# A decoder of two layers: recurrence and mixer reordered, weights loaded in slices, mask made by VectorE

## The chip, the cores and the metric

One core of a Trainium2 chip runs the whole kernel. The metric is the device time of one execution in microseconds, lower is better.

## The reference, cut to what matters

128 sequences of 64 tokens with width 128 (8192 rows, 64 tiles of 128 rows, two sequences a tile) go through six sublayers, each with a residual and a layer norm: causal self attention, cross attention to ctx, a mixture of 8 experts (2 a token), a memory, a mixer over ctx and a second mixture of experts (1 a token). The change touches the first, fourth and fifth. The memory is a recurrence over the 64 tokens of a sequence:

```
v_pred = k_t @ M
surprise = norm(v_t - v_pred)
M = layernorm_of_whole_matrix(M + eta * surprise * outer(k_t, v_t))
out = x + (q @ M) @ Wout.T
```

The mixer computes `gelu(x @ ctx.T) @ ctx` for each sequence. In cross attention keys with mask 0 get minus infinity.

## The kernel before, in words

The stages run one after another, each a block in which the engines have their own instruction lists and meet by semaphores. Within a block all engines go through the tiles by the same skewed loop (`skewed`, `half_way`): in step i each engine does a fixed list of operations for tiles i-4 to i+8, and the order of that list is the schedule. A tile index `t = i + 3` means that the operation runs three steps ahead. SP is a queue that only issues DMAs, in program order, waiting where the code says so.

**Self attention** (`attention` with `fill`). Before its loop SP waits for the zeros that it will later write into the buffers of the experts. In step 0 it loads the mask four times (L342). GpSimd's list of a step has the residual's bias (L391), the normalised output (L399), the expanded keys of tile i+3 (L407), the root of the variance (L419) and the output with the next bias (L434). In steps 4 to 7 GpSimd also turns a quarter of the integer mask into 0 or -1e30 in bf16 (L427); VectorE waits for all four after its loop, ahead of the end of the block.

**Recurrence** (`memory_recurrence`). The state matrix of a sequence is never formed: the 128 partitions hold the 128 sequences, and the state is a row of coefficients over the tokens so far. `g` holds three tables of products by pair of tokens: k.k (KK), v.v (VV) and weighted k.k (PP). In step t VectorE (one list, no loop at run time) gets the fresh coefficient from ScalarE's root (L1653), makes h2 (L1715), appends the coefficient to the state (L1717), moves the offset (L1719), forms the weights cv for GpSimd (L1724) and the product `row` of state and keys (L1727), sums up GpSimd's partial products of the last step (L1730), reduces `row` with the sums to h (L1733) and with the values to kv (L1739), forms `past` (L1737), mm_kept (L1744), z (L1749), the reciprocal of ScalarE's sigma (L1751), quad (L1753), mm (L1754), u (L1757), the scaled state (L1759), r2c, which ScalarE's next root waits for (L1761), and cross2 (L1763). GpSimd multiplies the keys of all later tokens by cv (L1636, up to 1024 elements a partition) and adds the halves (L1641).

**Memory read and mixer** (`memory_and_mixer`). The step's lists, with the line and the tile's distance:
- TensorE: a filler product (L1898), the gate product of tile i-3 (L1907, which waits for ScalarE's copy yt), the output product of i+3 (L1913), h of i+1 (L1919), m of i+5 (L1927), mix of i (L1934), read of i+4 (L1941), filler, the transposes of c and of xm for i+2 (L1952, L1953), that of y for i-2 (L1959).
- ScalarE: logits of i-3 (L1982), GELU of i+1 (L1990), mem of i+5 (L1997), read of i+4 (L2004), the copy xct of both transposes of i+2 (L2010), yt of i-2 (L2016).
- VectorE: residual of i+3 (L2036), norms of i+2 and i-1 (L2059), second residual of i, then statistics of tiles i+3 and i in pairs: bn_stats (L2045), bn_aggr (L2049), epsilon (L2054). Between these it pulls instructions of the routing of the first half of the tokens, from step 35 on.
- GpSimd: the kc product of i+6 (L1862) and two roots (L1870); from step 43 one indirect DMA a step that scatters a tile of tokens to its experts (L863).
- SP: in step 4 the packed weights of the second experts, 4112 KB in one DMA (L1821), and their b2 (L1822); every fourth step the store of y (L1828), x for eight tiles ahead (L1834) and c for four tiles ahead (L1840).

The weights' room also holds `g` during the recurrence, so they can't be loaded before it ends. After the mixer's loop VectorE routes the second half, and the second experts run.

The last instructions of VectorE's part of `attention`:

```
            if not f:
                skewed(dve, step, 4, 3, peeled=8)
                dve.wait_ge(fill["mask_made"], 4)
```

## Time and profile before

| | |
|---|---|
| runs shown | 1854.99, 1858.02, 1859.0 us; median 1858.02 |
| profiled execution | 1852.98 us, span 1851.2 us |
| busy | PE 1318.1, VectorE 1316.2, GpSimd 1107.5, ScalarE 1101.1 us |
| mean granted clock of TensorE | 0.872 |
| instructions | 59518 |

A timeline row gives the start and the length of an instruction in microseconds from the span's start, the engine (PE TensorE, PEld its weight loads, DVE VectorE, ACT ScalarE, POOL GpSimd, SPq the issuing queue), the line in the kernel, the operation, what it writes and reads, and in brackets how long the engine was idle before it and which instruction ended that. "x2" is two instructions in a row, merged. The length is not the rate: an engine starts the next independent instruction before the last has ended. In a row of waits stand the waiting instruction, the releasing one, the microseconds in total, the number of waits and the longest. Engines that are idle elsewhere than on the path cost nothing, so the shares of the whole span say little here.

### The profile page before, as it was taken

What the parts mean: (1) busy time and instruction counts of PE and PEld (TensorE: products, weight loads), DVE (VectorE), ACT (ScalarE), POOL (GpSimd) and SP (SyncE); (2) the same over time, 40 slices, a digit from 0 to 9 for tenths busy, and PEclk for the clock granted to TensorE, in tenths of its full rate; (3) what the DMA queues carried; (4) which work ended last, traced back from release to release, by engine and by line L of the source; (5) the groups of instructions that cost most, each with busy time, mean ns of one, the idle gap of its engine ahead of it and who ended that gap; (6) DMA issues with size and microseconds to landing.
All of it is one profiled execution on the core that took longest, in us unless ns stands there. A gap on an engine that the chain in (4) does not pass through costs nothing. (4 is left out here: it accounts for less than half of the span.)

```text
span 1851.2 us, 59518 instructions
## 1 busy us (share of the span) xinstructions
PE 1318.1 (71%) x18195; PEld 1068.4 (58%) x18196; DVE 1316.2 (71%) x4876; ACT 1101.1 (59%) x3183; POOL 1107.5 (60%) x1567
## 2 busy tenths in 40 slices
PE   6799997799979948999830999700002887859991
PEld 4577675577767737999730677500001675649991
DVE  5699998589999964444625666488886677655675
ACT  4577775588867736777632555455454565536674
POOL 3877777233336866777772444248973454877663
PEclk9999999799999978999975999855555999979995
DMA  2344444322213313333525354400000422222344
GB/s 80 86 109 114 109 113 104 118 57 59 57 48 77 87 56 87 91 98 109 153 90 162 67 108 95 80 1 1 1 1 23 162 73 64 79 70 85 90 119 121
DMA packets 208125, 152.80 MB, mean 83 GB/s; under 512 B 27120, under 2 KB 195440, under 8 KB 207600
## 3 DMA queue, kind: packets, MB, share of 16 engines
q1 hardware_dynamic: 194664, 123.56, 25.9%
q0 software_dynamic: 13312, 27.49, 4.5%
q8 instruction: 65, 1.06, 0.3%
q14 instruction: 84, 0.69, 0.1%
HBM read 76.24 MB, written 65.14 MB: 76 GB/s over the span
## 5 line engine op out<-in xcount | busy, mean ns | idle before, releaser
L1115 POOL DMA_INDIRECT expert_outputs<-ffn_run_y_all,ffn_run_ids x224 | 218.0, 973 | 87.1 <-issue 47.3
L1145 PE MATMUL ffn_run_up_ps<-ffn_run_xt,ffn_run_w_now 128*128 128x128 f32 x1792 | 248.4, 283 | 25.7 <-ACT ffn_run_w_now L1182 13.4
L1145 PEld LDWEIGHTS ffn_run_up_ps<-ffn_run_xt,ffn_run_w_now 128*128 128x128 f32 x1792 | 223.6, 196 | 38.2 <-ACT ffn_run_xt L1181 26.3
L863 POOL DMA_INDIRECT tokens_by_expert<-ffn_x_all,ffn_dest x192 | 190.2, 991 | 53.2 <-issue 49.8
L1154 PE MATMUL ffn_run_y_ps<-ffn_weights,ffn_run_h 128*128 x1216 | 173.2, 276 | 0.7 <-DVE ffn_run_y_all L1290 0.5
L1891 PE MATMUL mixer_m_ps<-mixer_mine,mem_state_coef 128*64 128x64 f32 x4 | 0.5, 334 | 228.0 <-DVE mixer_off_in L2028 228.0
L1154 PEld LDWEIGHTS ffn_run_y_ps<-ffn_weights,ffn_run_h 128*128 128x128 f32 x1216 | 154.6, 193 | 1.1 <-issue 1.1
L407 POOL TENSOR_TENSOR cross_k_ex<-cross_kt,k_pack 128x256 f32<-128x256 f32 x128 | 77.1, 621 | 124.2 <-ACT cross_kt L618 124.2
L1182 ACT COPY ffn_run_w_now<-ffn_weights 128x512 f32 x224 | 139.5, 623 | 0.1
L1636 POOL TENSOR_TENSOR recur_prod<-ffn_weights,recur_cv 128x124 f32<-128x124 f32 (+46 forms) x62 | 95.2, 1535 | 68.3 <-DVE recur_cv L1724 66.1
L1891 PEld LDWEIGHTS mixer_m_ps<-mixer_mine,mem_state_coef 128*64 128x64 f32 x4 | 0.3, 205 | 228.1 <-DVE mixer_ones L2026 228.1
L1273 DVE TENSOR_TENSOR ffn_run_h<-ffn_run_up_ps,ffn_run_act 128x256 f32<-128x256 f32 x144 | 61.0, 424 | 98.6 <-ACT ffn_run_act L1189 81.2
L407 POOL TENSOR_TENSOR self_k_ex<-self_kt,k_pack 128x256 f32<-128x256 f32 x128 | 75.7, 612 | 78.3 <-ACT self_kt L618 78.2
L1432 PE MATMUL products_idle_ps<-k_causal,k_ident_bf 128*128 128x512 bf16 x201 | 74.4, 395 | 63.9 <-DVE mem_state_eta L1531 63.9
L1870 POOL TENSOR_TENSOR mixer_rstd<-mixer_ve,k_pack 128x1 f32<-128x1 f32 x128 | 68.9, 552 | 81.9 <-DVE mixer_ve L2054 81.9
L1181 ACT COPY ffn_run_xt<-ffn_run_xt_ps 128x128 f32<-128x128 f32 x224 | 58.0, 259 | 82.4 <-PE ffn_run_xt_ps L1137 58.2
L612 ACT COPY self_prob_t<-self_pt_ps_ps 128x512 f32<-128x512 f32 x128 | 68.7, 589 | 52.2 <-PE self_pt_ps_ps L542 52.2
L1170 ACT ACTIVATE ffn_run_out<-ffn_run_r,ffn_run_shift,ffn_run_rstd 128x128 f32<-128x128 f32 x128 | 53.0, 482 | 70.3 <-DVE ffn_run_shift L1252 70.3
L1279 DVE TENSOR_TENSOR ffn_run_sums<-ffn_run_up_ps,ffn_weights 128x512 f32<-128x512 f32 x80 | 55.2, 690 | 48.2 <-PE ffn_run_up_ps L1145 40.9
L710 DVE TENSOR_REDUCE cross_top<-cross_s_ps_ps 128x16 f32<-128x1024 f32 x64 | 77.7, 1215 | 12.4 <-PE cross_s_ps_ps L507 12.4
L710 DVE TENSOR_REDUCE self_top<-self_s_ps_ps 128x16 f32<-128x1024 f32 x64 | 77.8, 1216 | 10.7 <-PE self_s_ps_ps L511 10.3
L1425 POOL TENSOR_TENSOR products_rr<-products_mse,k_pack 128x1 f32<-128x1 f32 x64 | 34.6, 540 | 83.6 <-DVE products_mse L1579 74.2
(334 smaller groups left out, 4656.5 us busy)
## 6 DMA issues: line engine op xcount, KB each, us to landing
ffn_run_x<-tokens_by_expert SPq DMA_DIRECT2D x56, 260.0 KB
tokens_by_expert<-fill_zeros SPq DMA_DIRECT2D x32, 292.5 KB, 2.8
ffn_run_yg<-expert_outputs SPq DMA_DIRECT2D x16, 512.0 KB, 4.2
memory_rows<-products_row SPq DMA_DIRECT2D x15, 390.0 KB, 10.1
ffn_weights<-memory_rows SPq DMA_DIRECT2D x15, 390.0 KB
tokens_by_expert<-fill_zeros SPq DMA_DIRECT2D x32, 162.5 KB, 2.6
ffn_weights<-in_pack_ffn SPq DMA_DIRECT2D x1, 4112.0 KB, 14.1
self_turned<-in_x_turned SPq DMA_DIRECT2D x64, 64.0 KB, 1.8
```

Source lines behind the costliest of these rows:

```text
L407: pool.tensor_tensor(k_ex[:, t.slot(2), b, :, :], kt[:, t.slot(2), b * S:(b + 1) * S].unsqueeze(1).to_broadcast([P, 4, S]), k["head_mask4" ...
L612: act.copy(prob_t[:, 4 * h:4 * h + 4, :], pt_ps[h][:, :, :]).then_inc(pt_copied, 1)
L710: dve.tensor_reduce(top[:, t.slot(2), :].rearrange("p (q h) -> p q h", q=4), s_ps, AX, ALU.max).then_inc(top_ready, 1)
L863: pool.indirect_dma_start(xs[h], bass.IndirectOffsetOnAxis(ap=self.dest[:, r, t:t + 1], axis=0), self.x_all[:, t, :], None)\
L1115: pool.indirect_dma_start(ys, bass.IndirectOffsetOnAxis(ap=ids[:, t:t + 1], axis=0), y_all[:, t, :], None)\
L1145: mm = nc.tensor.matmul(up_ps[t.slot(2)][:, c * P:(c + 1) * P], w_now[:, t.slot(2), c * P:(c + 1) * P], xt[:, t.slot(2), :], start=True, s ...
L1154: mm = nc.tensor.matmul(y_ps[t.slot(2)][:, 0:D], h[:, t.slot(4), c, :], w_down[:, bass.ds(e_now, 1), c, :], start=(c == 0), stop=(c == FC ...
L1182: act.copy(w_now[:, t.slot(2), :], w_up[:, bass.ds(e_ahead, 1), :].rearrange("p a n -> p (a n)")).then_inc(w_taken, 1)
L1273: dve.tensor_tensor(h[:, t.slot(4), :, :].rearrange("p c n -> p (c n)"), up_ps[s2][:, HID:2 * HID], act1[:, s2, :], ALU.mult)\
L1432: nc.tensor.matmul(idle_ps[:, :], k["ident_bf"][:, :], k["causal"][:, :, :], start=True, stop=True)
L1636: pool.tensor_tensor(pr, g[:, later(t), KK + 1:KK + 1 + 2 * half], cv[:, t % 2, 0:2 * half].unsqueeze(1).to_broadcast([P, rest, 2 * half]) ...
L1870: pool.tensor_tensor(rstd[n][:, s2, :], ve[n][:, s2, :], k["half"][:, 0:1], ALU.pow).then_inc(rstd_ready[n], 1)
```

## The change

- Self attention: GpSimd's four mask operations are gone; after its loop VectorE makes the whole mask in one operation, 4096 elements a partition, and the block ends when it is made. SP waits for the zeros in step 0, behind the first six loads of x turned.
- Recurrence: GpSimd builds two tables, keys times sums and keys times values, eight tokens at a time (the first ahead of its loop, seven in steps 0 to 5), in the room of the second experts' x_all. VectorE reduces the state with a table row to h and kv, so `row` and mm_kept are gone. h2 and h times key (hk) move to ScalarE, var_eps goes ahead of the root. mm is formed from quad and hk. The sum of the partial products runs at the end of the step before where it has fewer than 270 elements (18 of 62).
- Mixer: the turned ctx comes from DRAM, two tiles a DMA (ct), so TensorE's transpose of c and half of ScalarE's copy are gone; the gate product and the logits' copy go behind h and the GELU; TensorE waits for c in mix instead of in the transpose; VectorE's statistics of the two tiles are taken apart; the packed weights come in sixteen slices, one in every fourth step. `off_in` shares the room of a residual buffer.

The diff, with unchanged lines, declarations and arguments left out:

```diff
@@ -95,6 +95,12 @@
+def two(t):
+    g = t.c // 2
+    return (g if t.static else t.j * 4 + g), g % 2, (g // 2 + 1 if t.static else t.j * 2 + (g // 2 + 1))
...
@@ -332,10 +338,9 @@
-            if fill:
-                sp.wait_ge(fill["set"], 1)
...
+                if fill and i.static and i.c == 0:
+                    sp.wait_ge(fill["set"], 1)
...
@@ -420,12 +425,6 @@
-                if not cross and i.static and 4 <= i.c < 8:
-                    if i.c == 4:
-                        pool.wait_ge(fill["mask_loaded"], 64)
-                    mine = slice((i.c - 4) * (NT // 4), (i.c - 3) * (NT // 4))
-                    pool.tensor_scalar(fill["mask"][0:MASK_ROWS, mine, :], fill["mask_i"][0:MASK_ROWS, mine, :], 0.0, NEG, ALU.is_equal, ALU.mult)\
-                        .then_inc(fill["mask_made"], 1)
...
@@ -743,7 +742,10 @@
-                dve.wait_ge(fill["mask_made"], 4)
+                dve.wait_ge(fill["mask_loaded"], 64)
+                dve.tensor_scalar(fill["mask"][0:MASK_ROWS, :, :], fill["mask_i"][0:MASK_ROWS, :, :], 0.0, NEG, ALU.is_equal, ALU.mult)\
+                    .then_inc(fill["mask_made"], 1)
+                dve.wait_ge(fill["mask_made"], 1)
...
@@ -1597,36 +1599,53 @@
-def memory_recurrence(nc, stage, k, room, rows_back, coef, offset):
+def memory_recurrence(nc, stage, k, room, tables_room, rows_back, coef, offset):
...
+        tables = tables_room[:, :, :].rearrange("p t r -> p (t r)")
+        by_sum, by_value = (tables[:, at:at + S * (S + 1)].rearrange("p (t s) -> p t s", s=S + 1) for at in (0, S * (S + 1)))
...
+        def summed_ahead(t):
+            return (S - 1 - t) * ((t + 1) // 2) < 270
+        table_rows = {0: (1, 2), 1: (3,), 2: (4,), 3: (5,), 4: (6,), 5: (7,)}
...
+            def make_tables(j):
+                rows, n = slice(8 * j, 8 * j + 8), 8 * j + 8
+                pool.tensor_tensor(by_sum[:, rows, 0:n], g[:, rows, KK:KK + n], sv2[:, 0:n].unsqueeze(1).to_broadcast([P, 8, n]), ALU.mult)\
+                    .then_inc(tabled, 1)
+                pool.tensor_tensor(by_value[:, rows, 0:n], g[:, rows, KK:KK + n], g[:, rows, VV:VV + n], ALU.mult).then_inc(tabled, 1)
+            pool.wait_ge(rows_back, ROWS_BACK)
+            pool.wait_ge(doubled, 2)
+            make_tables(0)
...
@@ -1640,6 +1659,8 @@
+                for j in table_rows.get(t, ()):
+                    make_tables(j)
...
@@ -1649,18 +1670,25 @@
-                act.wait_ge(root_asked, t + 1)
-                act.activation(fresh[:, t:t + 1], v["r2c"], ACT.Sqrt, bias=g[:, t, VV + 1 + t:VV + 2 + t]).then_inc(root_ready, 1)
...
+                act.wait_ge(root_asked, t + 1)
+                act.activation(fresh[:, t:t + 1], v["r2c"], ACT.Sqrt, bias=g[:, t, VV + 1 + t:VV + 2 + t]).then_inc(root_ready, 1)
+                act.wait_ge(root_ready, 2 * t + 1)
+                if t:
+                    act.wait_ge(cross_set, t)
+                act.activation(v["h2"], fresh[:, t:t + 1], ACT.Identity, scale=dd[:, t:t + 1], bias=v["cross2"]).then_inc(h2_ready, 1)
+                act.wait_ge(h2_ready, t + 1)
+                if t:
...
-                act.wait_ge(root_ready, 2 * t + 1)
-                act.wait_ge(h2_ready, t + 1)
...
+                if t < S - 1:
+                    act.wait_ge(h_set, t + 1)
+                    act.mul(v["hk"], v["h"], g[:, t + 1, KK:KK + 1]).then_inc(hk_ready, 1)
...
@@ -1703,19 +1731,25 @@
-            cross_ready = last_scaled = done[0]
+            last_scaled = done[0]
...
+            def add_up(t):
+                rows, half = slice(t + 1, S), (t + 1) // 2
+                dve.wait_ge(sums_ready, t)
+                dve.tensor_reduce(common[:, rows], parts[:, t % 2, 0:(S - 1 - t) * half].rearrange("p (a b) -> p a b", b=half), AX,
+                                  ALU.add).then_inc(common_ready, 1)
...
-                need(cross_ready)
-                ts(v["h2"], c_t, dd[:, col], v["cross2"], ALU.mult, ALU.add).then_inc(h2_ready, 1)
...
+                if t:
+                    dve.wait_ge(cross_set, t)
...
-                need(last_scaled)
...
@@ -1724,44 +1758,40 @@
-                row_ready = put(tt(row[:, 0:nx + 1], state[:, 0:nx + 1], g[:, nx, KK:KK + nx + 1], ALU.mult))
-                if t:
-                    dve.wait_ge(sums_ready, t)
-                    dve.tensor_reduce(common[:, rest], parts[:, t % 2, 0:(S - nx) * ((t + 1) // 2)].rearrange("p (a b) -> p a b", b=(t + 1) // 2), AX,
-                                      ALU.add).then_inc(common_ready, 1)
-                need(row_ready)
-                h = put(ttr(out=junk[:, 1, 0:nx + 1], in0=row[:, 0:nx + 1], in1=sv2[:, 0:nx + 1], scale=1.0, scalar=0.0,
-                            op0=ALU.mult, op1=ALU.add, accum_out=v["h"]))
+                dve.wait_ge(tabled, 2 * (nx // 8 + 1))
+                ttr(out=junk[:, 1, 0:nx + 1], in0=state[:, 0:nx + 1], in1=by_sum[:, nx, 0:nx + 1], scale=1.0, scalar=0.0,
+                    op0=ALU.mult, op1=ALU.add, accum_out=v["h"]).then_inc(h_set, 1)
+                if t and not summed_ahead(t):
+                    add_up(t)
+                kv = put(ttr(out=junk[:, 2, 0:nx + 1], in0=state[:, 0:nx + 1], in1=by_value[:, nx, 0:nx + 1], scale=-2.0, scalar=0.0,
+                             op0=ALU.mult, op1=ALU.add, accum_out=v["kv_neg2"]))
...
-                kv = put(ttr(out=junk[:, 2, 0:nx + 1], in0=row[:, 0:nx + 1], in1=g[:, nx, VV:VV + nx + 1], scale=-2.0, scalar=0.0,
-                             op0=ALU.mult, op1=ALU.add, accum_out=v["kv_neg2"]))
-                if t:
-                    dve.wait_ge(quad_scaled, t)
-                need(h)
-                mm_kept_ready = put(stt(out=v["mm_kept"], in0=row[:, 0:1], scalar=v["h"], in1=quad_kept[:, ncol], op0=ALU.mult, op1=ALU.add))
-                if t:
...
-                    dve.wait_ge(kept, 2 * t)
...
-                need(z_ready, mm_kept_ready)
+                if t:
+                    dve.wait_ge(quad_scaled, t)
+                need(z_ready)
...
-                mm_ready = put(stt(out=mm, in0=z[:, ncol], scalar=c_t, in1=v["mm_kept"], op0=ALU.mult, op1=ALU.add))
+                dve.wait_ge(hk_ready, t + 1)
+                dve.wait_ge(quad_ready, t + 1)
+                mm_ready = put(stt(out=mm, in0=state[:, 0:1], scalar=v["hk"], in1=quad[:, ncol], op0=ALU.mult, op1=ALU.add))
...
-                dve.wait_ge(quad_ready, t + 1)
...
-                cross_ready = put(ttr(out=junk[:, 0, 0:nx + 1], in0=state[:, 0:nx + 1], in1=g[:, nx, PP:PP + nx + 1], scale=2.0 / N_MEM,
-                                      scalar=0.0, op0=ALU.mult, op1=ALU.add, accum_out=v["cross2"]))
+                ttr(out=junk[:, 0, 0:nx + 1], in0=state[:, 0:nx + 1], in1=g[:, nx, PP:PP + nx + 1], scale=2.0 / N_MEM,
+                    scalar=0.0, op0=ALU.mult, op1=ALU.add, accum_out=v["cross2"]).then_inc(cross_set, 1)
+                if nx < S - 1 and summed_ahead(nx):
+                    add_up(nx)
...
@@ -1817,8 +1850,6 @@
-                    n_packed = f.a["weights"].shape[1]
-                    sp.dma_start(f.weights[:, 0:n_packed], f.a["weights"]).then_inc(f.weights_in, 16)
...
@@ -1832,14 +1863,25 @@
+                t = i + 6
+                if t.exists() and t.c % 2 == 0:
+                    n, slot, uses = two(t)
+                    if t.after(4):
+                        sp.wait_ge(h_ready, t.count(less=3))
+                    sp.dma_start(ct[:, slot, :, :], ct_v[n]).then_inc(ct_loaded[slot], 16)
...
+                t = i
+                if t.exists() and t.c % 4 == 2:
+                    n = four(t)[0]
+                    sp.dma_start(f.weights[:, bass.ds(n * part, part)], f.a["weights"][:, bass.ds(n * part, part)]).then_inc(f.weights_in, 16)
+            part = f.a["weights"].shape[1] // (NT // 4)
...
-            sp.wait_ge(f.weights_in, 32)
+            sp.wait_ge(f.weights_in, 16 * (NT // 4 + 1))
...
@@ -1901,10 +1943,6 @@
-                t = i + -3
-                if t.exists():
-                    pe.wait_ge(f.yt_copied, t.count())
-                    nc.tensor.matmul(gate_ps[:, 384:392], yt[:, t.slot(2), :], f.w_gate[:, :], start=True, stop=True).then_inc(f.logits_ready, 1)
...
@@ -1913,10 +1951,17 @@
+                    n, slot, uses = two(t)
+                    if t.c % 2 == 0:
+                        pe.wait_ge(ct_loaded[slot], uses * 16)
...
-                    nc.tensor.matmul(h_ps[:, 0:P], xct[:, t.slot(2), 1, :], xct[:, t.slot(2), 0, :], start=True, stop=True).then_inc(h_ready, 1)
+                    nc.tensor.matmul(h_ps[:, 0:P], ct[:, slot, t.c % 2, :], xt[:, t.slot(2), :], start=True, stop=True).then_inc(h_ready, 1)
+                t = i + -3
+                if t.exists():
+                    pe.wait_ge(f.yt_copied, t.count())
+                    nc.tensor.matmul(gate_ps[:, 384:392], yt[:, t.slot(2), :], f.w_gate[:, :], start=True, stop=True).then_inc(f.logits_ready, 1)
...
@@ -1928,6 +1973,8 @@
+                    if t.c % 4 == 0:
+                        pe.wait_ge(c_loaded[slot], uses * 16)
...
@@ -1943,13 +1990,9 @@
-                    n, slot, uses = four(t)
-                    if t.c % 4 == 0:
-                        pe.wait_ge(c_loaded[slot], uses * 16)
...
-                    nc.tensor.transpose(turn_ps[:, P:2 * P], c[:, slot, t.c % 4, :], k["ident"][:, :])
...
@@ -1976,10 +2019,6 @@
-                t = i + -3
-                if t.exists():
-                    act.wait_ge(f.logits_ready, t.count())
-                    act.copy(f.logit[:, bass.ds(t.n, 1), :].rearrange("p a e -> p (a e)"), gate_ps[:, 384:392]).then_inc(f.logits_copied, 1)
...
@@ -1989,6 +2028,10 @@
+                t = i + -3
+                if t.exists():
+                    act.wait_ge(f.logits_ready, t.count())
+                    act.copy(f.logit[:, bass.ds(t.n, 1), :].rearrange("p a e -> p (a e)"), gate_ps[:, 384:392]).then_inc(f.logits_copied, 1)
...
@@ -2007,7 +2050,7 @@
-                    act.copy(xct[:, t.slot(2), :, :], turn_ps[:, 0:2 * P].rearrange("p (a n) -> p a n", a=2)).then_inc(turn_copied, 1)
+                    act.copy(xt[:, t.slot(2), :], turn_ps[:, 0:P]).then_inc(turn_copied, 1)
...
@@ -2073,6 +2116,11 @@
+                def part(n, t, which):
+                    if t.exists():
+                        statistics(n, t, which)
...
@@ -2083,6 +2131,12 @@
+                part(0, first, 0)
+                pull(2)
+                if second.exists():
+                    dve.wait_ge(mix_ready, second.count())
+                    add(1, second, xm[:, second.slot(4), :], mix_ps[:, 0:D])
+                part(0, first, 1)
...
@@ -2090,14 +2144,12 @@
-                if second.exists():
-                    dve.wait_ge(mix_ready, second.count())
-                    add(1, second, xm[:, second.slot(4), :], mix_ps[:, 0:D])
-                for part in range(3):
-                    pull(2)
-                    for n, t in enumerate((first, second)):
-                        if t.exists():
-                            statistics(n, t, part)
+                part(0, first, 2)
+                part(1, second, 0)
+                pull(2)
+                part(1, second, 1)
+                pull(2)
+                part(1, second, 2)
...
```

## Rows read from the trace of the kernel before

**Rows 1.** Windows, the recurrence's stretch: length, busy us of each engine, clock, DMA share, GB/s
```profile
1205.50:1417.00 211.50, 0.00 (x0) 0.00 (x0) 186.22 (x1343) 109.37 (x380) 148.61 (x124) 0.50 0.00 1
```

**Rows 2.** Timeline of GpSimd in self attention: start, length, engine, line, operation, idle before
```profile
39.84 1.19 POOL L407 TENSOR_TENSOR self_k_ex<-self_kt,k_pack 128x256 f32<-128x256 f32 x2 [2.77 <-ACT self_kt L618]
...
44.20 1.18 POOL L407 TENSOR_TENSOR self_k_ex<-self_kt,k_pack 128x256 f32<-128x256 f32 x2 [1.43 <-ACT self_kt L618]
...
46.00 3.65 POOL L427 TENSOR_SCALAR attn_mask<-fill_mask_i 98x1024 bf16<-98x1024 int32 x1
...
77.84 1.18 POOL L407 TENSOR_TENSOR self_k_ex<-self_kt,k_pack 128x256 f32<-128x256 f32 x2 [0.65 <-ACT self_kt L618]
```

**Rows 3.** Timeline, end of self attention
```profile
321.07 0.15 DVE L697 TENSOR_SCALAR self_ve<-self_mv 128x1 f32<-128x1 f32 x1
...
327.35 0.34 SPq L367 DMA_DIRECT2D cross_x<-x  x1
```

**Rows 4.** Timeline, start of the kernel
```profile
6.21 0.43 DVE L228 CAST k_causal<-attn_narrow 128x512 bf16<-128x512 f32 x1 [5.16 <-DMA attn_narrow<-in_pack_narrow]
...
12.92 0.80 PE L570 MATMUL self_front_ps<-self_turned,attn_self_pack 128*128 128x128 f32 x2 [0.35 <-ACT self_bo_all L590]
```

**Rows 5.** Timeline of VectorE, one step of the recurrence
```profile
1244.91 0.27 DVE L1715 TENSOR_SCALAR recur_h<-recur_fresh,recur_dd,recur_cross 128x1 f32<-128x1 f32 x1 [0.28 <-ACT recur_fresh L1653]
1245.10 0.15 DVE L1717 COPY recur_dve_ps<-recur_fresh 128x1 f32<-128x1 f32 x1
...
1245.50 0.47 DVE L1730 TENSOR_REDUCE recur_dve_ps<-recur_parts 128x51 f32<-128x306 f32 x1
...
1246.00 0.30 DVE L1737 SCALAR_TENSOR_TENSOR recur_dve_ps<-recur_dve_ps,recur_rho,ffn_weights 128x51 f32<-128x51 f32 x1
...
1246.44 0.26 DVE L1749 SCALAR_TENSOR_TENSOR recur_dve_ps<-recur_square,recur_fresh,recur_dve_ps 128x51 f32<-128x51 f32 x1
...
1246.74 0.27 DVE L1753 SCALAR_TENSOR_TENSOR recur_quad<-recur_dve_ps,recur_fresh,recur_quad_kept 128x51 f32<-128x51 f32 x1
1246.92 0.22 DVE L1754 SCALAR_TENSOR_TENSOR recur_dve_ps<-recur_dve_ps,recur_fresh,recur_mm_kept 128x1 f32<-128x1 f32 x1
...
1248.15 0.27 DVE L1715 TENSOR_SCALAR recur_h<-recur_fresh,recur_dd,recur_cross 128x1 f32<-128x1 f32 x1 [0.28 <-ACT recur_fresh L1653]
```

**Rows 6.** Timeline of GpSimd, a middle step of the recurrence
```profile
1299.57 2.17 POOL L1636 TENSOR_TENSOR recur_prod<-ffn_weights,recur_cv 128x1020 f32<-128x1020 f32 x1
...
1303.24 2.11 POOL L1636 TENSOR_TENSOR recur_prod<-ffn_weights,recur_cv 128x990 f32<-128x990 f32 x1
```

**Rows 7.** Timeline of TensorE and ScalarE in the mixer
```profile
1433.78 0.49 PE L1913 MATMUL mixer_out_ps<-k_small,mixer_read 128*128 128x128 f32 x2
...
1435.84 0.49 PE L1913 MATMUL mixer_out_ps<-k_small,mixer_read 128*128 128x128 f32 x2
...
1504.56 0.39 PE L1907 MATMUL mixer_gate_ps<-k_small,mixer_yt 128*128 128x8 f32 x2 [0.38 <-ACT mixer_yt L2016]
...
1505.53 0.45 ACT L1990 ACTIVATE mixer_g_bd<-mixer_h_ps 64x64 f32<-64x64 f32 x2 [0.29 <-PE mixer_h_ps L1919]
...
1506.91 0.27 ACT L2016 COPY mixer_yt<-mixer_gate_ps 128x128 f32<-128x128 f32 x1
```

**Rows 8.** Waits within the mixer: who waited for whom, us, times, longest
```profile
DVE mixer_r L2036 <- PE mixer_out_ps L1913: 48.2, 55, 7.9
...
PEld mixer_turn_ps L1952 <- DMA mixer_c<-in_ctx: 7.9, 4, 4.2
```

**Rows 9.** DMA issues of the page: KB each, median us from issue to landing
```profile
ffn_weights<-in_pack_ffn SPq DMA_DIRECT2D x1, 4112.0 KB, 14.1
...
products_x<-x SPq DMA_DIRECT2D x16, 256.0 KB, 3.1
```

**Rows 10.** Timeline of GpSimd in the mixer, with scatters
```profile
1600.43 1.12 POOL L1870 TENSOR_TENSOR mixer_rstd<-mixer_ve,k_pack 128x1 f32<-128x1 f32 x2
...
1603.16 1.09 POOL L1870 TENSOR_TENSOR mixer_rstd<-mixer_ve,k_pack 128x1 f32<-128x1 f32 x2
```

22 lines of the change are left out of this document (13 added, 9 removed).

## The prediction

> **What bounds the kernel now.** The kernel runs its stages one after another, so an edit is worth what it does to its own stage. I read the busy times by stage first: the recurrence takes 211.5 us with TensorE idle and VectorE busy for 186 [rows 1]. The profiled execution has a span of 1851.2 us and took 1852.98; the median of the runs shown is 1858.02, 5.0 more. I sum against 1852.98 and put the difference on the median.
>
> *Self attention* (timeline of GpSimd). In the steady loop the pair of key expansions comes every 4.36 us; once the four mask operations of 3.65 us run, from 44.20 to 77.84, five intervals take 33.64 us [rows 2]. At 4.36 they would take 21.8. So the mask makes GpSimd the limit for five steps and costs 11.8 us of the whole kernel, since every later tile waits behind it.
>
> *Recurrence* (timeline of VectorE). One step, here the thirteenth, lasts from 1244.91 to 1248.15, 3.24 us, nearly all of it VectorE's dependent chain, and 63 such steps fill the stage [rows 1, 5]. In the middle steps GpSimd is just as full: its big product starts at 1299.57 and again at 1303.24, 3.67 us later, with no idle time noted before it [rows 6].
>
> *Mixer* (timelines of TensorE and ScalarE). In the steady step TensorE's gate product starts at 1504.56 after waiting for ScalarE's copy of yt, then the h product, whose GELU starts at 1505.53; ScalarE does mem, read, xct and yt back to back, and yt begins at 1506.91 and takes 0.27; 0.05 later the next gate product can start, 2.67 us after the last [rows 7]. Before the gate belongs to the step, output products are 1435.84 - 1433.78 = 2.06 us apart [rows 7]. VectorE waits for the output product 48.2 us over 55 steps, 0.88 each, so it needs about 2.67 - 0.88 = 1.8 us of instruction starts; TensorE waits for a late load of c four times, 7.9 us together [rows 8], the longest 4.2 while the 4112 KB of weights, put on the same queue at once, took 14.1 us to land [rows 9]. Once the scatters begin, GpSimd's pair of roots comes every 2.73 us, with root pair, scatter and kc product back to back [rows 10]: there GpSimd is already the limit.
>
> **The change part by part.**
>
> *Mask off GpSimd.* -11.8 us [rows 2]. The VectorE operation has 4096 elements a partition instead. Nearest row: a cast of 512 in 0.43 us [rows 4], so 8 x 0.43 = 3.4 us by that rate. The other end is GpSimd's own 4 x 3.65 = 14.6; I take VectorE's row, which has the engine and the kind of conversion. VectorE's last instruction of the stage starts at 321.07, and the next stage issues its first load at 327.35, after the last stores have landed [rows 3]. Less a barrier of about 1 us VectorE has some 5 us, and 3.4 is covered (at 14.6 the stage would end 9.5 later); its wait for the mask's loads was met some 250 us earlier, and nothing is queued behind it but the end of the stage. What may not be covered is GpSimd, whose last root, y and y_next run in the same 3.4 us: I take +0.8, between 0 and 3.4. The Trainium skill (SBUF — State Buffer, section "SBUF: two separate sides") says that a VectorE operation using both read ports locks GpSimd out for its whole length; by that the term would be near +3.4, and I make it a rival below.
>
> *First loads ahead of the zeros.* Six loads start some 3 us sooner. The first projection starts at 12.92, and what it waited for last is ScalarE's bo_all, fed by VectorE's widened bias, not a load [rows 4]. 0, at most -1. Every wait that stood behind those six loads (the mask's four loads, the zeros, the residuals) moves up with them.
>
> *Recurrence, part on the path.* By starts within the step [rows 5]. h2 leaves VectorE and runs on ScalarE beside the copy, ahead of sigma: -0.19 at the head (1244.91 to 1245.10); the row product also goes, but the h reduction comes ahead of the big reduction in its place and waits for the moved offset, so the big reduction starts 0.43 after the step's begin instead of 0.59: -0.16 in all. From there to z it was 0.94; kv and `past` now follow it (0.38 + 0.12), and z waits for `past`, 0.30 + 0.03, with no other work between: 0.83, -0.11. But mm now waits for the end of quad (0.27 + 0.04) where it followed 0.18 after its start: +0.13. Sum -0.14 a step. In the 44 steps that keep the reduction inside (products of 270 elements or more), GpSimd's 3.6 us holds some 23, so 21 x 0.14 = -2.9. In the other 18 the reduction runs after cross2, while ScalarE takes the root: another -0.14, together 18 x 0.28 = -5.0.
>
> *Tables on GpSimd.* Fourteen extra products in steps 0 to 5, of 128 to 512 elements, 4480 elements together. From 0.59 us for 256 elements [rows 2] and 2.11 for 990 [rows 6] one costs 0.06 + 0.0021 an element: 10.1 us. Up to step 3 they fit beside GpSimd's own two operations. In steps 4 and 5 its own work is 1.9 by the same price (348 and 174 elements, with gaps) and the tables 2.0 and 2.3 (two of 448, two of 512): 3.9 and 4.2 in steps of 2.8, so it falls 2.5 us behind, and VectorE waits for its sums in steps 6 and 7: +2.5. Below nothing, if some of it is absorbed; above, all 10.1. The new waits (tabled, cross_set) are met earlier in the step. Recurrence together -5, bounds -12 and +1.
>
> *Mixer order.* The gate product now follows h, so h no longer waits for yt. The ring left is read copy, output product, h, GELU, logit, mem, read: the 2.06 of the start-up steps plus the logit copy, about 2.2. VectorE in its new order: 1.8 of starts plus two exposed waits in the second tile's statistics, 2.2 to 2.4. TensorE loses a transpose. I take 2.3 against 2.67, -0.37. It holds in the 34 steps before routing starts: -12.6. In the 9 steps with routing VectorE has some 14 us of extra instructions, -0.3 each, -2.7. In the 16 steps with scatters GpSimd stays at 2.73 [rows 10]: 0. End 0.5 shorter. -15.8.
>
> *c turned by DMA and slices.* ct adds 32 loads of 128 KB. On SP the ct load of step i waits for the h product of tile i+3, so SP runs two TensorE steps ahead of itself in its own order; behind that wait are c (needed two steps later, in mix, instead of in the transpose) and the slice. A group of 256 KB lands in 3.1 us in the products stage [rows 9]; six transfers like these in 9 us are far from filling the queue. The big weight transfer becomes sixteen of 257 KB, so the stalls on c go: -7.9 [rows 8]; bounds 0 and -9. The last slice is issued at tile 62 and lands before the routing of the second half ends. The Trainium skill (DMA: Bandwidth & Descriptors, section "Bandwidth") says to batch transfers to 1 MiB or more; the slices break that, but nobody waits for one, so the sum stays.
>
> Mixer -24, bounds -34 and -10.
>
> **Sum.** -11.0 - 5 - 24 = -40: 1852.98 to 1813, as a median 1858.0 - 40 = **1818 us**.
>
> **The rivals.**
> 1. *VectorE's own chain limits the mixer* at 2.5 us and more: with the statistics of one tile no longer paired with the other's, each waits for itself. For it: the self-made waits of 0.1 to 0.2. Against: at 2.67 it idles 0.88 a step [rows 8]. The steps then give 34 x 0.17 = 6, routing nothing: mixer -14, 1828.
> 2. *The recurrence gives nothing*: mm behind quad and z behind `past` cost what the removed instructions save, and the tables the rest: 1823.
> 3. *The mask holds GpSimd* for its whole 3.4 us at the end of the stage: 1821. GpSimd then shows a gap in its last tile.
> 4. *More*: GpSimd absorbs the tables in its idle time and the mixer runs at 2.1: 1805.
> 5. *Slower than before*: the ct loads starve TensorE. A pair is asked for when tile i+3's product is done and needed at tile i+6, so the tile can't be shorter than (landing + 0.5) / 3. At 3 to 4 us of landing this is 1.5 and hidden. To lose all 40 us the tile must be 3.3, landing 9.4 us; under the scatters and the slices at, say, 11 us it is 3.8, 64 x 0.9 = +58 less the other gains 16: 1900. Only the weight transfer of 4112 KB took that long [rows 9], and it is cut up.
> 6. *The change doesn't do what it says* in the mixer: c still late because SP stands behind ct: only the order's part comes, 1826.
>
> **How the numbers follow.** Forecast 0.50, rival 1 0.16, 2 0.10, 3 0.08, 4 0.09, 5 0.02, 6 0.05. A change within 0.2% (3.7 us, about what a measurement of this kernel can tell from none) needs two stages to give nothing: 0.01 out of the sum of the first cases. Faster 0.97, same 0.01, slower 0.02. The range: the likely bounds give -56 to -24, so 1802 to 1834.
>
> **What would show it.** Right: key expansions every 4.4 us through steps 4 to 8; one VectorE mask operation of 2 to 4 us before 326; steps of the recurrence near 2.8 at both ends, 3.1 between, 3.6 in the middle, with a bulge at steps 6 and 7; output products 2.3 us apart, none waiting for a load; 2.7 under scatters. Wrong: GpSimd not the limit there, `past` to z longer than 0.33, or TensorE waiting for ct.

## The result, and the profile after

The kernel takes 1813.5 us after the change (median of 4 runs, 1809.8 to 1815.6) and 1857.1 before (4 runs), a ratio of 0.976 with a 95% interval of 0.974 to 0.978. That is 43.6 us less; the forecast was 40 less, 1818 in a range of 1802 to 1834. The profiled execution took 1809.84 with a span of 1808.1.

I compare by stage. Each boundary is the start of an instruction that both kernels have.

| from, to | before | after | change | forecast |
|---|---|---|---|---|
| start to the first load of cross attention | 327.4 | 319.3 | -8.1 | -11.0 |
| to the first load of the first experts | 370.5 | 368.3 | -2.2 | 0 |
| to the first load of the products | 313.4 | 313.2 | -0.2 | 0 |
| to the first root of the recurrence | 196.2 | 197.0 | +0.8 | 0 |
| to its last root | 207.3 | 205.1 | -2.2 | -5 |
| to the end of the routing behind the mixer | 224.6 | 193.0 | -31.6 | -24 |
| to the end | 211.8 | 212.2 | +0.4 | 0 |

*Self attention.* The timeline of GpSimd in the steps where the mask was made, as [rows 2]:

```profile
44.76 1.19 POOL L412 TENSOR_TENSOR self_k_ex<-self_kt,k_pack 128x256 f32<-128x256 f32 x2 [1.44 <-ACT self_kt L617]
49.12 1.18 POOL L412 TENSOR_TENSOR self_k_ex<-self_kt,k_pack 128x256 f32<-128x256 f32 x2 [1.02 <-ACT self_kt L617]
...
67.22 1.18 POOL L412 TENSOR_TENSOR self_k_ex<-self_kt,k_pack 128x256 f32<-128x256 f32 x2 [1.00 <-ACT self_kt L617]
```

Five intervals take 67.22 - 44.76 = 22.5 us, where they took 33.6. At its end the stage gives something back. VectorE's new operation in its timeline, then what GpSimd does in its own:

```profile
311.10 2.53 DVE L746 TENSOR_SCALAR attn_mask<-fill_mask_i 98x4096 bf16<-98x4096 int32 x1
```

```profile
311.46 2.83 POOL L404 TENSOR_SCALAR self_y<-self_r,self_mv,self_rstd 128x128 f32<-128x128 f32 x1
314.26 0.56 POOL L424 TENSOR_TENSOR self_rstd<-self_ve,k_pack 128x1 f32<-128x1 f32 x1
...
315.23 0.79 POOL L404 TENSOR_SCALAR self_y<-self_r,self_mv,self_rstd 128x128 f32<-128x128 f32 x1
```

The same y takes 0.79 in the next tile. The first one took 2.0 us more and ended 0.66 behind VectorE's operation (314.29, 313.63), so it did nearly all of its own work after it.

*Recurrence.* One step in the timeline of VectorE, the one that starts at 1247.79 (the seventeenth; the same step before took 3.31, this one 3.32). Its parts answer to those of [rows 5]:

```profile
1247.79 0.16 DVE L1752 COPY recur_dve_ps<-recur_fresh 128x1 f32<-128x1 f32 x1 [0.27 <-ACT recur_fresh L1677]
...
1247.99 0.18 DVE L1758 SCALAR_TENSOR_TENSOR recur_cv<-recur_dve_ps,ffn_weights 128x17 f32<-128x17 f32 x1
...
1248.22 0.55 DVE L1740 TENSOR_REDUCE recur_dve_ps<-recur_parts 128x47 f32<-128x376 f32 x1
...
1248.80 0.30 DVE L1770 SCALAR_TENSOR_TENSOR recur_dve_ps<-recur_dve_ps,recur_rho,ffn_weights 128x47 f32<-128x47 f32 x1
1249.13 0.27 DVE L1774 SCALAR_TENSOR_TENSOR recur_dve_ps<-recur_square,recur_fresh,recur_dve_ps 128x47 f32<-128x47 f32 x1
...
1249.51 0.27 DVE L1780 SCALAR_TENSOR_TENSOR recur_quad<-recur_dve_ps,recur_fresh,recur_quad_kept 128x47 f32<-128x47 f32 x1
1249.88 0.23 DVE L1783 SCALAR_TENSOR_TENSOR recur_dve_ps<-recur_dve_ps,recur_hk,recur_quad 128x1 f32<-128x1 f32 x1
1250.21 0.22 DVE L1786 SCALAR_TENSOR_TENSOR recur_u<-recur_dve_ps,recur_rho,recur_kv_neg 128x1 f32<-128x1 f32 x1
...
1250.49 0.26 DVE L1789 TENSOR_SCALAR recur_r2c<-recur_u,recur_rho,recur_vv_neg 128x1 f32<-128x1 f32 x1
```

The reduction starts 0.43 after the step's begin and `past` to z is 0.33, as forecast. From z's start to mm's it is 1249.88 - 1249.13 = 0.75, where [rows 5] have 1246.92 - 1246.44 = 0.48. Look at the gaps between an instruction's end and the next one's start. z follows `past` by 0.03 (1248.80 + 0.30, 1249.13). But quad follows z by 0.11, mm follows quad by 0.10 and u follows mm by 0.10.

By groups of steps (from one root to the next, in us):

| steps | reduction | before | after |
|---|---|---|---|
| 0 to 10 | ahead of the root (but in step 9) | 33.9 | 32.9 |
| 11 to 21 | inside | 36.5 | 37.1 |
| 22 to 43 | inside, GpSimd full | 76.8 | 76.6 |
| 44 to 53 | inside | 32.6 | 32.9 |
| 54 to 62 | ahead of the root | 27.5 | 25.7 |

Step 7 alone takes 3.99 between neighbours of 2.86.

*Mixer.* Two steps of TensorE and ScalarE in the timeline, as [rows 7]:

```profile
1490.01 0.27 PE L2002 MATMUL mixer_gate_ps<-k_pack,mixer_y 128*128 128x128 f32 x1
1490.21 0.27 ACT L2053 COPY mixer_xt<-mixer_turn_ps 128x128 f32<-128x128 f32 x1
...
1490.44 0.39 PE L1951 MATMUL mixer_out_ps<-k_small,mixer_read 128*128 128x128 f32 x2
1490.66 0.39 PE L1960 MATMUL mixer_h_ps<-mixer_xt,mixer_ct 128*128 128x128 f32 x2
1490.88 0.29 PE L1964 MATMUL mixer_gate_ps<-k_small,mixer_yt 128*128 128x8 f32 x2
...
1491.08 0.45 ACT L2029 ACTIVATE mixer_g_bd<-mixer_h_ps 64x64 f32<-64x64 f32 x2 [0.44 <-PE mixer_h_ps L1960]
...
1492.56 0.38 PE L1951 MATMUL mixer_out_ps<-k_small,mixer_read 128*128 128x128 f32 x2
```

Output products are 2.12 apart, and neither h nor gate is preceded by idle time. The windows of the mixer (length, busy us of PE, PEld, DVE, ACT, POOL, clock, DMA share, GB/s), for the steady tiles, those with routing and those with scatters:

```profile
1421.85:1497.70 75.85, 75.30 (x545) 64.00 (x544) 65.76 (x341) 54.32 (x236) 49.95 (x102) 1.00 0.54 153
1497.70:1528.70 31.00, 20.61 (x148) 16.91 (x147) 28.01 (x136) 17.20 (x67) 14.33 (x27) 1.00 0.32 92
1528.70:1571.60 42.90, 35.19 (x257) 30.14 (x255) 32.57 (x162) 27.42 (x112) 39.17 (x62) 1.00 0.53 147
```

The 34 steady steps took 97.7 before and 75.9 now, 2.23 each; the nine with routing 36.3 and 31.0; the sixteen with scatters 45.8 and 42.8. No row of the waits names a load of c any more [rows 8]. TensorE counts as busy for all of the steady stretch, but that alone doesn't make it the bound: two of its products in each step are fillers.

### The profile page after: what moved, and what is told of

Same layout as the page of the kernel before. It is cut to its first block and busy times, and to the rows that moved or that the text cites. A ratio compares the mean times of both kernels' runs of the same rounds, so it can differ in the third digit from the quotient of the medians.

```text
span 1808.1 us, 59668 instructions
## 1 busy us (share of the span) xinstructions
PE 1298.3 (72%) x18131; PEld 1061.6 (59%) x18132; DVE 1302.7 (72%) x4687; ACT 1130.3 (63%) x3310; POOL 1107.6 (61%) x1579
## 5 line engine op out<-in xcount | busy, mean ns | idle before, releaser
L709 DVE TENSOR_REDUCE cross_top<-cross_s_ps_ps 128x16 f32<-128x1024 f32 x64 | 77.8, 1215 | 11.8 <-PE cross_s_ps_ps L506 11.8
L1139 PE MATMUL ffn_run_xt_ps<-k_pack,ffn_run_x 128*128 128x128 f32 x224 | 62.7, 282 | 32.0 <-DMA ffn_run_x<-tokens_by_expert 31.1
```

The costliest lines, as they stand in the source:

```text
L709: dve.tensor_reduce(top[:, t.slot(2), :].rearrange("p (q h) -> p q h", q=4), s_ps, AX, ALU.max).then_inc(top_ready, 1)
L1139: nc.tensor.transpose(xt_ps[t.slot(2)][:, 0:P], x[:, slot, t.c % 4, 0:D], k["ident"][:, :]).then_inc(x_turned, 1)
```

## The experiments

All times are medians beside runs of the kernel before on the same chip (1856.7 to 1858.4 there), and the edits are shown in short form. Executions of one kernel lie up to 6 us apart (1818.5 to 1824.3 in the first run below), so I read small effects from the stage they belong to.

Part of this is TensorE's speed at the start. In the nine kernels that have the changed kernel's self attention word for word, that stage takes 319.2 to 324.1 us. TensorE's transposes of the probabilities, some 25 us into the kernel, take 0.27 to 0.28 us each in the three shortest (and in the kernel before), and 0.39 to 0.43 in the six others, where the next pair of key expansions comes up to 2.6 us later. In the run with the mask on GpSimd they take 0.42 as well, and there the windows 20:25 and 25:30 show a mean granted clock of 0.84 and 0.81, a mixture of its two levels (1.2 and 2.4 GHz). In the slowest of the others no clock is recorded for this stretch, so there the clock is read from the lengths alone. A few us of a whole time are thus not the edit's.

**Mask back on GpSimd.**

```diff
-dve.tensor_scalar(mask[all rows], mask_i[all rows], 0.0, NEG, is_equal, mult)
+if 4 <= i.c < 8: pool.tensor_scalar(mask[quarter], mask_i[quarter], 0.0, NEG, is_equal, mult)
```

> The changed kernel with the mask made by GpSimd again, in four operations in steps 4 to 7 of self attention; all else as changed. Theory (the trace after): moving the mask off GpSimd saved 10.6 us in those steps and gave 2.0 back at the stage's end, where GpSimd's y took 2.83 us instead of 0.80 beside VectorE's mask operation. So this kernel should take 8.6 us more than the changed one, about 1822; the intervals of the key expansions are 7.1 us again for four steps, and the last y of the stage takes 0.80. Rival (nothing is lost at the end, the trace's 2.83 is a chance reading): 10.6 to 11.8 more, 1824 to 1825.

It took 1821.2 (ratio to before 0.980, 0.978 to 0.982), 7.7 more than the changed kernel. Four intervals are 7.1 again, and the last y's take 0.80. The theory holds in its parts: 10.6 gained in the loop (the first expansion of the changed kernel comes 0.6 later than before, the last 10.0 sooner), 2.0 lost at the end.

**The mask operation with turned views.**

```diff
-dve.tensor_scalar(mask[...], mask_i[...], 0.0, NEG, is_equal, mult)
+dve.tensor_scalar(mask[...].rearrange("p n s -> p s n"), mask_i[...].rearrange("p n s -> p s n"), 0.0, NEG, is_equal, mult)
```

> The same mask operation on VectorE, but with both views turned, so that neighbouring elements of an access lie 64 elements apart. Theory (VectorE's contiguous form, 4096 elements in 2.53 us, shuts GpSimd out of memory while it runs): the turned form runs at the rate of VectorE's two-operand rows (1024 elements in 1.21 us, so 4.8 us), GpSimd's y beside it takes 0.80 again, and the stage ends when the mask does, 0.3 to 1 us sooner than in the changed kernel: about 1813. Rival (any large VectorE operation slows GpSimd's y, whatever its form): y takes 4 us or more, and the stage ends 2 us later, 1815.5.

It took 1817.9 (0.978, 0.976 to 0.981), and the theory fell. VectorE's operation in its timeline, and GpSimd's beside it in its own:

```profile
312.25 9.64 DVE L746 TENSOR_SCALAR attn_mask<-fill_mask_i 98x4096 bf16<-98x4096 int32 x1
```

```profile
312.61 9.44 POOL L404 TENSOR_SCALAR self_y<-self_r,self_mv,self_rstd 128x128 f32<-128x128 f32 x1
322.01 0.56 POOL L424 TENSOR_TENSOR self_rstd<-self_ve,k_pack 128x1 f32<-128x1 f32 x1
```

The turned form is nearly four times as slow, and GpSimd's y takes 9.44 for 0.80 beside it. From the last key expansion to the first load of cross attention it is 30.9 us, 6.6 more than in the changed kernel; the rival had the direction and wrote 2. The exclusion doesn't hang on neighbouring elements. It is not complete to the end, though: y ends 0.16 behind the mask here and 0.66 behind it in the form before, so most of y's own 0.80 ran beside the last part of the turned operation.

**The mask on ScalarE.**

```diff
-dve.tensor_scalar(mask[...], mask_i[...], 0.0, NEG, is_equal, mult)
+act.activation(mask[...], mask_i[...], Identity, bias=neg, scale=-NEG)   # after ScalarE's loop
```

> The changed kernel with the mask made by ScalarE after its loop in self attention (mask times 1e30 minus 1e30, one operation of 4096 elements a partition) instead of VectorE. In the trace after ScalarE's last instruction of the stage ends at 306.2, and GpSimd's last at 316.6. At the rate of its 1024 elements in 1.06 us the mask takes 4.2 us and ends before 311. Theory (VectorE's mask operation, in whichever form, shut GpSimd out for its length; ScalarE does not): GpSimd's y beside it takes 0.80 instead of 2.83, and the stage ends 2.0 us sooner, 1811.5. Rival (any engine's large operation on these tiles does that): y as long as before, no gain.

It took 1811.7 (0.975, 0.972 to 0.977). ScalarE's operation, and GpSimd's at the same time:

```profile
307.58 3.72 ACT L654 ACTIVATE attn_mask<-fill_mask_i,self_neg 98x4096 bf16<-98x4096 int32 x1
```

```profile
309.13 0.80 POOL L405 TENSOR_SCALAR self_y<-self_r,self_mv,self_rstd 128x128 f32<-128x128 f32 x1
310.06 0.56 POOL L425 TENSOR_TENSOR self_rstd<-self_ve,k_pack 128x1 f32<-128x1 f32 x1
```

y takes 0.80 under the whole mask operation. From the last key expansion to the first load of cross attention it is 22.3 us, where the changed kernel has 24.3. The 2.0 are back, and it was VectorE's operation that held GpSimd up; that the total is 1.8 lower can't be told from nothing by itself. The Trainium skill (SBUF — State Buffer, section "SBUF: two separate sides") has this as a lock on a pair of ports that only VectorE and GpSimd share, held for a whole instruction. The 2.83 and the 0.80 agree; the 9.44 agrees in its length, but y's end, 0.16 behind the mask's, comes too early for a lock that lasts to the very end of the operation.

**The recurrence of before.** The function of the kernel before, all else as changed.

> The changed kernel with the recurrence of the kernel before. Theory (the steps of the trace after): the new recurrence saves 2.5 us in all, nothing in the steps that keep the reduction inside, 0.3 in each of the last nine, and loses 1.1 in step 7 to the tables. So this kernel takes 2 to 3 us more than the changed one, about 1816. Rival (the prediction's sum): 5 us more, 1818.5.

It took 1812.1 (0.975, 0.974 to 0.977), which can't be told from the changed kernel's 1813.5. By its roots the recurrence takes 207.1 against 205.1. So the whole rewriting of this stage saves 2 us, less than two executions differ by.

**The late wait asked first.**

```diff
-                if t:
-                    dve.wait_ge(quad_scaled, t)
                 need(z_ready)
+                if t:
+                    dve.wait_ge(quad_scaled, t)
...
-                dve.wait_ge(hk_ready, t + 1)
                 dve.wait_ge(quad_ready, t + 1)
+                dve.wait_ge(hk_ready, t + 1)
...
-                dve.wait_ge(inverse_ready, t + 1)
                 need(mm_ready, kv)
+                dve.wait_ge(inverse_ready, t + 1)
```

> The changed kernel with the order of two waits swapped at three places of the recurrence (ahead of quad, of mm and of u), so that the wait that is met last is asked first. Theory: where an instruction has two waits and the second asked is the late one, it starts 0.10 to 0.11 us after its producer's end (quad, mm, u in the trace after), where the late one is asked first 0.03 (z). Each swap gives 0.07, three give 0.2 a step; over the steps that VectorE's chain limits (some 20 with the reduction inside, 20 without) that is 6 to 8 us: about 1806.5. Where GpSimd is the limit (steps 23 to 43) nothing. Rival A (what counts is the number of waits, not their order): no change, 1813.5. Rival B (the 0.07 is the latency of these operands, PSUM or a scalar read from memory): no change either, and the gaps stay in the trace.

It took 1803.9 (0.970, 0.969 to 0.972), and the recurrence 196.5 instead of 205.1. A step of it in VectorE's timeline:

```profile
1253.74 0.27 DVE L1774 SCALAR_TENSOR_TENSOR recur_dve_ps<-recur_square,recur_fresh,recur_dve_ps 128x46 f32<-128x46 f32 x1
...
1254.05 0.27 DVE L1780 SCALAR_TENSOR_TENSOR recur_quad<-recur_dve_ps,recur_fresh,recur_quad_kept 128x46 f32<-128x46 f32 x1
1254.35 0.23 DVE L1783 SCALAR_TENSOR_TENSOR recur_dve_ps<-recur_dve_ps,recur_hk,recur_quad 128x1 f32<-128x1 f32 x1
1254.61 0.22 DVE L1786 SCALAR_TENSOR_TENSOR recur_u<-recur_dve_ps,recur_rho,recur_kv_neg 128x1 f32<-128x1 f32 x1
```

The gaps are 0.04, 0.03 and 0.03. The operands, their memories and the number of waits are the same as in the changed kernel, only the order in which two waits are asked differs, so rivals A and B are out. The last nine steps take 23.7 instead of 25.7, steps 11 to 21 take 34.8 instead of 37.1; where GpSimd is full (22 to 43) it is 75.9 instead of 76.6.

**A met wait added ahead of a late one.**

```diff
+                if t:
+                    dve.wait_ge(weights_ready, t)
                 need(appended)          # ahead of cv
...
+                dve.wait_ge(weights_ready, t + 1)
                 need(u)                 # ahead of r2c
```

> The changed kernel with a wait that has long been met added ahead of the one late wait of cv and of r2c in the recurrence; nothing else. Theory (an instruction whose late wait is not the first asked starts some 0.05 to 0.07 later): in the trace after, cv starts 0.04 and r2c 0.06 after its producer's end; here both start 0.10 or more after it, the step of the first and last steps goes from 2.80 to 2.90, those of 3.3 to 3.4, and the recurrence takes 4 to 5 us more than the 205.1 of the changed kernel: about 1818. Rival (the gaps belong to the operands): gaps and steps as in the changed kernel.

It took 1820.3 (0.980, 0.977 to 0.983), and the recurrence 212.4, 7.3 more. cv now starts 0.12 after its producer's end, r2c 0.11:

```profile
1254.52 0.22 DVE L1788 SCALAR_TENSOR_TENSOR recur_u<-recur_dve_ps,recur_rho,recur_kv_neg 128x1 f32<-128x1 f32 x1 [0.46 <-DVE recur_dve_ps L1785]
...
1254.85 0.27 DVE L1792 TENSOR_SCALAR recur_r2c<-recur_u,recur_rho,recur_vv_neg 128x1 f32<-128x1 f32 x1
...
1255.48 0.16 DVE L1752 COPY recur_dve_ps<-recur_fresh 128x1 f32<-128x1 f32 x1 [0.27 <-ACT recur_fresh L1677]
...
1255.76 0.18 DVE L1760 SCALAR_TENSOR_TENSOR recur_cv<-recur_dve_ps,ffn_weights 128x18 f32<-128x18 f32 x1
```

The short steps went from 2.80 to 2.91. The loss is larger than I wrote: the two waits cost 0.11 a step in the short steps, nearly as much in those with GpSimd full (78.4 against 76.6 over 22), and 2.1 over steps 11 to 21, where this run has more of the pauses that are told of at the end.

**TensorE's and ScalarE's order of before** in the mixer: the gate product ahead of the output product and h, the logits' copy ahead of GELU.

> The changed kernel with the order of TensorE and ScalarE in the mixer as before: the gate product ahead of the output product and h, the logits' copy ahead of GELU. VectorE's new order, the loaded turned c and the slices stay. Theory A (the prediction's ring, yt to gate to h to GELU and round to yt, set the 2.67): the mixer's steady step goes from 2.2 to 2.6 or 2.7, 34 steps times 0.45 = 13 to 15 us more, some 1828. Theory B (VectorE's order was what counted): 0 to 3 us more, 1815.

It took 1822.0 (0.981, 0.978 to 0.984). The steady step is 2.45 instead of 2.14 to 2.21, and the 34 steps take 84.2, 8.3 more. It lies between both theories. The waits in that stretch show the ring of [rows 7] again:

```profile
PEld mixer_gate_ps L1949 <- ACT mixer_yt L2059: 19.0, 33, 0.7
```

It turns in 2.45 and not in 2.67. The difference lies in c's transpose, which is gone in this run too, and VectorE is not in this ring. First the kernel before, then this run:

```profile
1506.33 0.27 PE L1953 MATMUL mixer_turn_ps<-k_pack,mixer_xm 128*128 128x128 f32 x1
1506.64 0.37 ACT L2010 COPY mixer_xct<-mixer_turn_ps 128x256 f32<-128x256 f32 x1
```

```profile
1472.72 0.27 PE L1996 MATMUL mixer_turn_ps<-k_pack,mixer_xm 128*128 128x128 f32 x1
1473.03 0.27 ACT L2053 COPY mixer_xt<-mixer_turn_ps 128x128 f32<-128x128 f32 x1
```

ScalarE's copy starts 0.31 after the transpose of xm in both. That transpose comes 1.77 after the gate product before (1504.56) and 1.68 here (1471.04), with one transpose fewer ahead of it, and yt follows the copy by 0.27 before (1506.91) and 0.16 here (1473.19): 0.09 and 0.11.

**VectorE's order of before** in the mixer: y and the second residual ahead of the statistics, these in pairs.

> The changed kernel with VectorE's order in the mixer as before: y and the second residual ahead of the statistics, which run in pairs for both tiles. TensorE's and ScalarE's new order stays. Theory A (TensorE's and ScalarE's ring was the bound): 0 to 3 us more than the changed kernel, 1815. Theory B (the first tile's statistics, which wait for the second residual here, feed the turn of xm and so the ring): the step goes to 2.4 to 2.6, 7 to 14 us more, some 1824.

It took 1835.7 (0.989, 0.986 to 0.991): 13.8 more in the 34 steady steps (2.6 each), 5.1 more in the nine with routing, 1.0 with scatters. Theory B holds, with the steady steps near its upper end and the total beyond it. The timeline of the mixer's steady part shows how, first on VectorE, then on GpSimd:

```profile
1497.35 0.26 DVE L2097 TENSOR_SCALAR mixer_ve<-mixer_mv 128x1 f32<-128x1 f32 x2
1497.67 0.29 DVE L2079 SCALAR_TENSOR_TENSOR mixer_r<-mixer_x,mixer_out_ps 128x128 f32<-128x128 f32 x1
1498.24 0.35 DVE L2102 TENSOR_SCALAR mixer_xm<-mixer_r,mixer_mv,mixer_rstd 128x128 f32<-128x128 f32 x1 [0.28 <-POOL mixer_rstd L1912]
```

```profile
1497.58 1.06 POOL L1912 TENSOR_TENSOR mixer_rstd<-mixer_ve,k_pack 128x1 f32<-128x1 f32 x2 [1.17 <-DVE mixer_ve L2097]
```

In pairs both variances come at once, GpSimd roots them one after the other from then on, and xm waits for it; then TensorE turns xm, ScalarE copies it, h follows. Unpaired, the first root runs while VectorE is at y and the second tile's statistics.

**c turned by TensorE again**, no loads of the turned c.

> The changed kernel with c turned by TensorE again (one transpose a tile, the copy with 256 elements instead of 128), no loads of the turned c. In the trace after TensorE is busy 9.00 of 9.00 us in the steady steps. Theory A (TensorE is full, so its sum is the step): a transpose of 0.27 with a start every 0.14 to 0.25, so 0.14 to 0.25 more a step over 34 steps and some of the others: 5 to 10 us more, 1819 to 1824. Theory B (a ring through ScalarE and VectorE sets the step and TensorE's full look is the two filler products): 0.1 a step from ScalarE's longer copy, 3 us more, 1816.

It took 1830.0 (0.986, 0.983 to 0.989), 11.0 more in the steady steps. More than both theories, and for a reason that neither had. TensorE's output products are 2.3 to 2.6 us apart in three steps of four and 3.1 to 3.7 in each fourth. From the waits of the mixer:

```profile
PEld mixer_turn_ps L1985 <- DMA mixer_c<-in_ctx: 17.1, 13, 2.1
```

TensorE waits 13 times for c. With transposes c is needed in the tile i + 2, otherwise in the tile i, two steps later, and the load is asked for at the same place in both. So the loaded ct takes a transpose away and gives c's own loads two steps of room.

**One load of the weights** (4112 KB, in step 4), no slices.

> The changed kernel with the second experts' weights in one DMA of 4112 KB in step 4 of the mixer, as before; all else as changed. Theory (the slices took the stall away): the tiles behind the load lose what they lost before, 7.47 and 4.09 where 2.67 was the rule, 6.2 us, or somewhat more, since the loads of the turned c stand in the same queue and are needed three tiles after they are asked for: 6 to 10 us more, some 1821. Rival (with the turned c loaded ahead there is slack, and the stall would have gone without slices): 0 to 2 us more, 1814.5.

It took 1824.6 (0.981, 0.978 to 0.984). One step takes 13.11 and the next 3.30, 11.5 more in the steady steps, from one wait:

```profile
PEld mixer_mix_ps L1978 <- DMA mixer_c<-in_ctx: 10.0, 1, 10.0
```

The theory holds, a little beyond its upper end; the load of c for the next four tiles stands behind 4 MB. It costs more than before (6.2 in the same two steps). That fits the shorter step, in which the queue is less far ahead in time, but no run separates it. The Trainium skill (DMA: Bandwidth & Descriptors, section "Bandwidth") advises transfers of 1 MiB or more; here sixteen of 257 KB are 11.5 us better than one of 4112, since nobody waits for the slices and others wait behind the big one.

**The first experts' weights in slices too**, in cross attention.

> The changed kernel with the first experts' weights in sixteen slices over cross attention too, where they are one DMA of 3072 KB in its step 4. Theory (that load delays a tile's inputs: the key expansions of tiles 7 and 8 are 5.75 us apart in the trace after and 7.91 in the one before, 4.37 around them): the stage is 1.4 to 3.5 us shorter, the gap goes to 4.4 to 4.6: some 1811. Rival (the slices delay each fourth tile by a little, as they stand on the same queue ahead of loads that are needed sooner): gap gone, but nothing gained or 1 to 3 us lost over the stage, 1813 to 1816.

It took 1812.7 (0.974, 0.972 to 0.977), no difference that can be told. The gap is gone (4.37 between tiles 7 and 8), but the stage takes 368.6 us, where the kernels with one load take 367.3 to 370.5. The rival holds. What the slices cost elsewhere in the stage isn't settled.

**Combined**: mask on ScalarE, late waits first, tables spread, and the order of GpSimd's own waits in steps 20 to 44:

```diff
-        table_rows = {0: (1, 2), 1: (3,), 2: (4,), 3: (5,), 4: (6,), 5: (7,)}    # both tables of each
+        table_rows = {0: ((1, 0), (1, 1), (2, 0)), 1: ((2, 1), (3, 0)), 2: ((3, 1), (4, 0)), 3: ((4, 1),), 4: ((5, 0),),
+                      5: ((5, 1),), 6: ((6, 0),), 7: ((6, 1),), 8: ((7, 0),), 9: ((7, 1),)}
...
+                if 20 <= t <= 44:
+                    pool.wait_ge(sums_ready, t)      # its own last sum, late where GpSimd is full
                 pool.wait_ge(weights_ready, t + 1)
```

> The changed kernel with what paid above, and two edits that the traces suggest. The mask on ScalarE (2.0 us), the late wait asked first ahead of quad, mm and u (8.6 us), the tables of the recurrence spread singly over steps 0 to 9 instead of in pairs over steps 0 to 5 (step 7 took 3.99 us between neighbours of 2.86: 1.1 us), and on GpSimd in steps 20 to 44 of the recurrence its own late wait asked first (its product starts 0.14 us after its sum's end where it is the limit; 0.07 in each of some 20 steps: 1.4 us). Sum 13, from 1813.5: about 1800, recurrence 194. If the two new edits give nothing: 1803, recurrence 196.5, and step 7 still near 4.

It took **1800.7 us** (0.969, 0.968 to 0.971; 1799.9 to 1801.5), 12.8 less than the changed kernel, and the recurrence 194.1. Step 7 is 2.76, steps 22 to 43 take 74.6 (75.9 with VectorE's swaps alone). GpSimd's product now follows its sum by 0.08, in its timeline:

```profile
1299.24 2.17 POOL L1665 TENSOR_TENSOR recur_prod<-ffn_weights,recur_cv 128x1020 f32<-128x1020 f32 x1
1301.49 1.11 POOL L1670 TENSOR_TENSOR recur_parts<-recur_prod 128x510 f32<-128x510 f32 x1
1302.68 2.11 POOL L1665 TENSOR_TENSOR recur_prod<-ffn_weights,recur_cv 128x986 f32<-128x986 f32 x1
```

## Why the prediction was right, and where its steps missed

The total was right (-43.6 for -40), with one stage's miss against another's: the recurrence and self attention gave 6 us less, the mixer 8 more. That it came so near is in part luck.

- **Mask.** -11.8 in the loop was right in kind and 1.2 too large: freed, the intervals are 4.4 to 4.9 for a while and not all 4.36, and the first key expansion comes 0.6 later. The VectorE operation took 2.53 for the 3.4. The term for GpSimd at the stage's end was mis-sized, 2.0 for 0.8. Its mechanism was the third rival's, who had 3.4: GpSimd was held until the operation ended, but that was shorter, and part of it ran while GpSimd was at something else.
- **First loads.** No gain was right. They are issued 2.6 us sooner (7.96 for 10.58), and the first projection waits for bo_all as before.
- **Recurrence.** The saving at the head (-0.16) and from the reduction to z (1.01 to 0.91 with 376 elements, -0.10 for -0.11) came as worked out. The last nine steps, with the reduction ahead, gained 1.8, 0.2 each for the 0.28. The step that failed is "mm now waits for the end of quad (0.27 + 0.04)": I took the gap behind a dependent instruction from a place where it has one wait or the late one first. In this change quad got a second wait and mm two of its own, each time with the late one asked last. z to mm cost +0.27 and not +0.13, so the sum of an inside step was +0.01 for -0.14. That is the second rival's place, "mm behind quad", though not its size. Swapping those waits gave all of the missing gain and more.
- **Tables.** +2.5 in steps 6 and 7 came as +1.1 in step 7, where VectorE waits 1.01 for GpSimd's sums.
- **Mixer, order.** 2.3 was forecast and 2.23 came, but not for the reason given. The forecast had nearly the whole gain from the gate product's new place and counted VectorE's new order as a cost. With VectorE's old order back and all else as changed the step is 2.60, 0.07 under the 2.67; with TensorE's and ScalarE's old order back it is 2.45. So both orders are needed, and VectorE's is worth more. Rival 1 (VectorE's chain at 2.5) was wrong by its sign: unpairing shortened the way from the second residual to xm instead of adding exposed waits, since GpSimd's roots no longer come in one pair ahead of xm. The steps with routing gained 5.3 for the 2.7, and with VectorE's old order 5.1 of that is lost again. The reserve that the prediction gave VectorE was also too large: its 0.88 a step averages in the stage's first wait (7.9) and the one behind the big load (5.0), and in the steady steps VectorE waits 0.5 to 0.8.
- **Mixer, c.** -7.9 was forecast. The two steps at the big load lost 6.2 before and nothing now, and two steps with scatters 2.8 (3.85 and 4.32 for 2.67): -9.0, the bound. I put all of it down to the slices; the runs show two causes. Without slices one wait of 10.0 comes back, and without ct thirteen waits of 17.1.
- **Cross attention.** 0 was forecast, -2.2 came. The two tiles at the load of the first weights lie 7.91 apart before and 5.75 after, with no edit near them; in other runs of this stage the length moved by 3 us. It is no part of the change that I can show.

The parts don't add up. Undone one at a time (TensorE's and ScalarE's order, slices, ct, VectorE's order) they cost 9, 13, 14 and 20 us in the mixer's loop, of a stage that gained 31.6 in all: each lifts another limit of the same step, and with any one back the other three together keep 12 to 23 of the 31.6.

## What to carry to other kernels

Where an instruction of such a chain has several waits, ask the one that is met last first: here that was worth 8.6 us of 205, with no other edit. Price an added dependence with the number and the order of its waits, from a row that has the same. And before an operation moves from GpSimd to VectorE, look at what GpSimd does at the new place; ScalarE may be the better home.
